# Local-attention scores as 64x64 quarter tiles of the array, with masked key blocks left out

## What was changed

Each score product (128 queries x 128 keys of one head, 64 rows deep) is written as two, one for queries 0 to 63 and one for queries 64 to 127, on the column halves of the array. In the oldest key block the second half takes keys 64 to 127 only, in the newest block the first half takes keys 0 to 63 only. The part of PSUM that is no longer written is overwritten by `shift` (newest block) or not used (oldest block).

```diff
                         for hi in range(2):
                             rows = slice(64 * hi, 64 * hi + 64)
                             p = 2 * q + pair
-                            i = E.matmul(ppS[:, 2 * pair + hi, 128 * s:128 * (s + 1)],
-                                         q_ring[t % 2][rows, p], k_ring[(t - 2 + s) % 4][rows, p],
-                                         start=True, stop=True, tile_position=(64 * hi, 0))
+                            for half in range(2):
+                                part = slice(64 * half, 64 * half + 64)
+                                a, b = (64 if s == 0 and half else 0), (64 if s == 2 and not half else 128)
+                                i = E.matmul(ppS[part, 2 * pair + hi, 128 * s + a:128 * s + b],
+                                             q_ring[t % 2][rows, p, part],
+                                             k_ring[(t - 2 + s) % 4][rows, p, a:b],
+                                             start=True, stop=True,
+                                             tile_position=(64 * hi, 64 * half))
                             if s == 2:
                                 i.then_inc(p_sc, 1)
```

## The computation

```python
# Q, K, V: (8, 16 heads, 2048, 64); W = WINDOW = 256; nb = Sx // W
Kw = jnp.concatenate([Kp[:, :, :-1], Kp[:, :, 1:]], axis=3)   # block before, own block
Vw = jnp.concatenate([Vp[:, :, :-1], Vp[:, :, 1:]], axis=3)
i = jnp.arange(W)[:, None]
j = jnp.arange(2 * W)[None, :]
base = (j > i) & (j <= i + W)          # each query sees itself and the 255 keys before it
sc = jnp.einsum('bhnid,bhnjd->bhnij', Qb, Kw) / np.sqrt(D).astype(np.float32)
sc = jnp.where(mask[None, None], sc, -jnp.inf)
p = jax.nn.softmax(sc, axis=-1)
out = jnp.einsum('bhnij,bhnjd->bhnid', p, Vw)
...
out = gl * local + gr * rem
return out @ w_out
```

## Where the time went without the edit

| | |
|---|---|
| median of 3 runs | 1437.12 us (1425.71 to 1564.84) |
| the profiled execution | 1420.89 us, span 1419.3 us |
| spans of the 8 cores | 1412.0 to 1419.3 us |
| mean granted TensorE clock of each core | 0.979 to 0.984 |
| PE, PEld busy | 1340.2 us (94%), 764.9 us (54%) |
| DVE, ACT, POOL busy | 640.1 us (45%), 380.4 us (27%), 469.7 us (33%) |
| chain that ended last | PE 86%, DMA 5%, DVE 3%, issue 2% |

### Its profile

One profiled execution on the slowest core, in us unless ns is written; L12 is line 12 of the kernel. 1 busy time (PEld: TensorE's weight loads), 2 busy tenths in 40 slices (PEclk: granted clock), 3 DMA queues, 4 the chain that ended last, 5 costly groups with the idle time before them and its releaser, 6 DMA issues.

```text
span 1419.3 us, 21713 instructions; the slowest of 8 cores (1412.0 to 1419.3 us)
## 1 busy us (share of the span) xinstructions
PE 1340.2 (94%) x6684; PEld 764.9 (54%) x6712; DVE 640.1 (45%) x1311; ACT 380.4 (27%) x1068; POOL 469.7 (33%) x406
## 2 busy tenths in 40 slices
PE   6599999999999999998799999999999999999993
PEld 5244444444444444645655666666666666666651
DVE  4976421002000000002444434677777777777764
ACT  2111211011110101104101124444455444444532
POOL 0711217003212110001121135555555566656521
PEclk9899999999999999999899999999999999999997
DMA  7335432112223124143656453222223233222001
GB/s 224 90 112 150 153 91 72 45 45 74 78 75 100 60 72 151 50 151 110 150 172 215 130 147 105 75 76 78 88 109 99 93 103 101 94 92 90 31 30 45
DMA packets 76400, 142.84 MB, mean 101 GB/s; under 512 B 5504, under 2 KB 47232, under 8 KB 75264
## 3 DMA queue, kind: packets, MB, share of 16 engines
q1 hardware_dynamic: 36736, 114.18, 25.8%
q10 hardware_dynamic: 39552, 27.27, 6.0%
HBM read 97.26 MB, written 44.17 MB: 100 GB/s over the span
## 4 chain that ended last, share of the span: by engine, by line
PE 86%; DMA 5%; DVE 3%; issue 2%; ACT 1%; SPq 1%; POOL 1%; POOLq 0%; ACTq 0%; DVEq 0%
PE ppS L517 17%; PE pp L795 16%; PE ppS L513 8%; PE pp L517 7%; PE ppS L735 6%; PE pp L775 6%; PE pp L513 5%; PE pp L819 4%; PE pp L694 4%; PE pp L750 4%; PE pp L656 4%; DMA gr_d<-grT 1%; PE pp L613 1%; PE pp L468 1%; DMA rem_d<-rst 1%
## 5 line engine op out<-in xcount | busy, mean ns | idle before, releaser
L1543 POOL TENSOR_SCALAR Pb<-Pb,small 128x256 f32<-128x256 f32 (+1 forms) x256 | 241.9, 962 | 240.2 <-DVE small L1115 240.2
L1396 ACT ACTIVATE Pb<-ppS,small 128x256 f32<-128x256 f32 (+1 forms) x256 | 118.4, 473 | 247.7 <-DVE small L1104 247.7
L517 PE MATMUL ppS<-S,wt 128*128 128x512 f32 x320 | 146.3, 601 | 6.4 <-DVE S L939 5.6
L1472 POOL TENSOR_TENSOR wt<-wr 128x512 f32<-128x512 f32 x16 | 20.7, 1292 | 378.8 <-DMA wr<-wq 189.4
L795 PE MATMUL pp<-wob,mix 128*128 128x512 f32 x256 | 128.2, 605 | 1.1 <-DVE mix L1133 1.0
L969 DVE SCALAR_TENSOR_TENSOR stage<-ppS,U 128x512 f32<-128x512 f32 x24 | 16.6, 692 | 248.8 <-PE ppS L517 148.1
L795 PE MATMUL pp<-woa,mix 128*128 128x512 f32 x256 | 128.6, 605 | 0.0
L517 PEld LDWEIGHTS ppS<-S,wt 128*128 128x128 f32 x320 | 60.9, 193 | 81.5 <-issue 81.5
L1518 POOL CAST tern<-pkt 128x512 bf16<-128x512 int32 x16 | 9.7, 609 | 276.0 <-DVE pkt L1025 276.0
L735 PE MATMUL ppS<-kring,qring 64*128 64x128 f32 x1440 | 98.0, 281 | 1.1 <-ACT grT L1378 1.1
L750 PEld LDWEIGHTS pp<-identt,Pb 128*128 128x128 f32 x496 | 61.9, 141 | 66.4 <-issue 65.8
(11 more groups left out here) (154 smaller groups left out, 2124.6 us busy)
## 6 DMA issues: line engine op xcount, KB each, us to landing
xr<-x SPq DMA_DIRECT2D x16, 512.0 KB, 5.6
wr<-wq SPq DMA_DIRECT2D x16, 512.0 KB, 4.9
q_d<-stage ACTq DMA_DIRECT2D x32, 256.0 KB, 2.9
wr<-wk SPq DMA_DIRECT2D x16, 512.0 KB, 4.2
k_d<-stage ACTq DMA_DIRECT2D x32, 256.0 KB, 2.4
v_d<-stage ACTq DMA_DIRECT2D x32, 256.0 KB, 2.0
grb<-gr_d SPq DMA_DIRECT2D x16, 512.0 KB, 6.5
rem_d<-rst SPq DMA_DIRECT2D x32, 256.0 KB, 3.0
```

The source lines that it names most:

```text
L517: i = E.matmul(bank, b[:, k], a[:, k], start=start and k == 0, stop=(k == 3), skip_group_check=True)
L1396: E.activation(Pb[d % 2][:, j, 256 - n:256], ppS[:, j, 384 - n:384], AF.Exp, bias=col(c_nm + 4 * (d % 2) + j), accum_out=col(c_l + 4 * (d ...
L1543: i = E.tensor_scalar(Pb[d % 2][:, j, 256 - n:256], Pb[d % 2][:, j, 256 - n:256], col(c_r + 4 * (d % 2) + j), None, OP.mult)
```

## Timing with the edit

Run time went down by 1.3%.

| | before | after |
|---|---|---|
| all runs | 1425.71, 1437.12, 1484.59, 1564.84 us | 1407.64, 1412.03, 1413.04, 1422.99 us |
| ratio of the undisturbed runs | | 0.9874, 95% interval 0.9825 to 0.9923 |
| profiled execution, span | 1420.89 us, 1419.3 us | 1412.03 us, 1410.5 us |
| spans of the 8 cores | 1412.0 to 1419.3 us | 1398.9 to 1410.5 us |
| one full step of the scores | 1.54 us | 1.26 us |

The kernel became 1.3% faster by the ratio, where slower by 4% was forecast. The median of before contains disturbed runs, so the ratio goes by the undisturbed ones, and even of these half (8 of the 16 of before beside the experiments) have two cores with a granted clock of 0.963 to 0.967 and take 1435.9 to 1440.6 us, against 1423.1 to 1429.0 us for the others.

The account below looks back on a forecast made before the run. TensorE was taken to bound the kernel from about 860 us; score steps at +1.0 us (from +1.0 to +1.5) in 60 full steps add +60 us to a base of 1430 to 1437 us: 1493 us, range 1430 to 1532.

Parts of the forecast that it names:

- The prediction's own way to the other side: Score steps: all four quarters run at once, step 1.28 us, 60 steps save 15 us, about 1420 us; within 2%: chance 0.21.
- two at a time: Score steps on TensorE: four quarters still overlap only in pairs, 48 records take 2.6 to 3.1 us against 1.54 us.
- premise of program order: Score matmuls on TensorE: if they start in program order, only one product's second record and the next's first can overlap.
- The second argument: Weight loads in the scores: 64 moving columns cost 111 ns each, no less than 128, so halved streams save little.

## Review

### Why the prediction was wrong

**What was right.** From about 860 us on TensorE bounds the kernel, and what the scores give up reaches the end almost whole. The sum of the score steps fell from 93.7 to 78.4 us, 15.3 us; the span of a core, among those with a granted clock of 0.975 or more, fell by 14.6 us. (The ratio of whole runs, 1.3%, would be 18 us, with an interval of 11 to 25 us.) The prediction's own way to the other side, all four quarters at once and a step of 5/6 of 1.54 us = 1.28 us, about 1420 us, is what came, with 1.27 us. That the number fits so well is in part luck: the trimming gave less than a sixth of 1.54 us (0.203 and not 0.257 us), and the narrow tiles gave 0.067 us that it had not counted.

**Main cause of the measured outcome.** The four quarters of the array run at the same time, each with its own stream of products, and each stream became a sixth shorter. With quarters that stream all 128 keys a step of the scores took 1.471 us, with the trimmed ones 1.268: 0.203 us, three quarters of the gain. Each tile has four of its twelve records in a step cut from 128 to 64 columns, that is from a distance of 109 ns to one of about 57: 4 x 52 = 208 ns. The last quarter of the gain, 0.067 us, comes from the narrow tiles themselves: with nothing trimmed they already made the step 1.471 instead of 1.538 us.

**The step that failed: "two at a time".** The prediction took it that the two records of one float32 product run one after the other on their tile, that matmuls start in program order, and that so only the second record of a product can overlap with the first of the next, whatever the number of tiles. From this came 48 records at two abreast, 2.6 us for a step, +60 us for the kernel. With quarters and nothing trimmed, four records start within 20 ns, and four more every 109 ns. A step has 48 records in 1.47 us, 31 ns each, where a pure two-abreast rate of 64 ns would have made it 3.1 us. The premise of program order is wrong across tiles: with the quarters ordered by query half, the second half's first records started at 282 ns, when only 6 of the 12 records ahead of them had started. The trace before had already shown it. In its step the first records of both tiles started 7 ns apart, and the second ones 213 ns after them; by the rule of the prediction the other tile's first record would have waited for this tile's second, which stands ahead of it in the program. The prediction knew only the mean of 64 ns for a record, which fits both readings, and took the mean of two streams for a limit of two.

The Trainium skill, page "TensorE: Matmul & The Clock Gate", section "Part 3: Packing small matmuls — row/col tiling", says that a pack of row and column tiles lasts about as long as one matmul plus some 4 ns for each further tile. This case's traces agree in kind: four tiles start 6 to 7 ns apart. The same section says that matmuls start and end strictly in program order. The half-by-half order contradicts it for starts on different tiles (282 ns, 6 of 12 started), and the measurement decides; on the order of the ends no run here says anything, since ends are modelled.

**The second argument: short streams save little.** It came from the latent products, where records with 64 moving columns took 111 ns, no less than with 128. That was right for those tiles and did not carry over. There the weights have 128 columns. In the kernel before with the newest block cut to 64 keys and the tiles left at full width, a short pair of records was followed 59 ns later by the next, but the three intervals from there on took 335 ns as ever, and the step gained only 0.053 us. The weight loads kept their distance of 112 ns, just as in the kernel before. The trace of before has the same floor elsewhere: behind weights of 128 columns, float32 products with 32, 64 and 96 moving columns all follow each other after 111 or 112 ns, those with 160 after 136 ns (latent products and latent scores, start times of the trace). In quarter tiles a weight load has 64 columns and takes 133 ns instead of 188, and the short records do follow each other at 55 to 60 ns. So the narrow tiles are what makes the trimming pay. The price of 111 ns belonged to the weights, and the change halved the weights together with the stream. Twice the number of weight loads cost nothing that shows: with the same columns, 48 loads and 48 matmuls took 1.471 us, 24 and 24 took 1.538 us.

The Trainium skill's page "TensorEngine Tiling (Array Packing)", section "Instruction Overhead", states an overhead of about 60 cycles for each matmul. Here four records start 6 to 7 ns apart, so whatever a matmul costs beyond its columns does not add up over the tiles. On one tile the next record follows 109 ns after one of 128 columns and 55 to 60 ns after one of 64, so little is left for a cost that does not go by the columns.

**What the gain hangs on.** Two more things that the diff does at once. First, both halves are trimmed: with only the oldest block trimmed, so that one half still streamed 384 columns for a head, the step was 1.464 us, 0.007 less than untrimmed. Second, the four tiles follow each other closely in the program: ordered half by half, with the same records, the step was 1.537 us, no better than before, because the second half started 282 ns late and ran alone at the end.

**What stays open.** How far ahead TensorE can reach for an idle tile was not measured, nor why the start came 282 ns late and not sooner; the one order tried shows 6 waiting records passed. Which pass of a float32 product each of its two records is, the traces do not say.

### What to carry to other kernels

In this kernel (float32, 64x64 tiles) small matmuls on disjoint tiles of the array were separate streams: sum the columns of each tile, take the longest, and add the start, instead of counting instructions. Shorten the stream and the weights together, since a short stream behind a wide weight load gives its time back. Interleave the tiles in the program and trim all of them, as the step ends with the last one; and before a limit of concurrency is read from a mean, look at the start times of single records.

### What the runs showed of the hardware that was not expected

- Quarter tiles are slightly faster than two half tiles for the same columns: groups follow at 109 ns instead of 112, and the second group of a step starts at 160 instead of 213 ns. Step 1.471 against 1.538 us.
- Behind weights of 128 columns, float32 records with 32, 64 or 96 moving columns follow each other after 111 to 112 ns, no sooner than the score records with 128 moving columns before (112 ns).
- A matmul overtook up to six earlier ones that waited for another tile (quarters ordered by query half: records of the second half at 282 ns, with only 6 of the 12 records ahead of them started).
- Behind weights of 128 columns in row halves, two short records (64 columns) in a row were paid back to within 1 ns: 335 ns for three intervals against 336.
